# Product of Wv and Wo in four parts, in the passage from layer 1 to layer 2; the norms' weights first

## The chip, the cores and the metric

The kernel runs on one core of a Trainium2 chip. The metric is the time of one execution on the device, in microseconds (us), the median of three runs.

## What is computed

Four layers follow one another on 2048 rows of 256 numbers, each with a residual sum and a layer norm. Layer 2 is attention with the adjacency matrix added to its scores. Layer 3 is multi-head attention with 8 heads. The reference, cut:

```python
x = _layernorm(x + relu(aug @ x @ weight))            # layer 0
x = _layernorm(x + (inc @ x) / edge_degree)           # layer 1
q, k, v = x @ Wq.T + bq, x @ Wk.T + bk, x @ Wv.T + bv # layer 2
x = _layernorm(x + softmax(q @ k.T * scale + adj + adj) @ v)
# layer 3
scores = einsum('hqk,hmk->hqm', q, k) * kd ** (-0.5)
scores = scores + IDENTITY_BIAS * eye - MASK_VAL * (1.0 - adjacency)
x = _layernorm(x + einsum('hqm,hmk,hko->qo', softmax(scores), v, Wo))
```

## The kernel before

The adjacency matrix of the inputs has entries below one, so every edge but the diagonal is masked by 1e16 in layer 3: each row attends to itself only, and layer 3's attention becomes `x @ (Wv Wo)`. The kernel computes this product of the two weights, 256x256 with an inner size of 512, once (`wvo_sb`), and multiplies each row tile by it in layer 2's loop (`mix`). A general path stands behind a flag: the flag is set from counts of full edges and from the squared norms of Wq and Wk (`weight_norms`), which TensorE adds up over the partitions (`totals`).

Rows are worked in 16 tiles of 128. Each engine has its own program, written out by hand, and runs it strictly in that order; semaphores join them. `over_tiles` writes a step for each tile; `s` is the tile's parity. Layer 1's step on TensorE (`step1` in the tensor block) works tile `t` in four quarters `q`: `incidence_sum` is the matmul with the rows, after quarter 0 come the `values` of tile `t-2`, after quarter 2 the two transposes of the normed rows of tile `t-1`, and after quarter 3 `head_columns` for tile `t+2`. From tile 4 (`SPLIT_FROM`) half of the matmuls are in three parts of a rounded type. Step `TILES` and the one after it work no new tile of layer 1: this is the passage. In it stand the first scores of layer 2 (`scores(0, 0, ...)`), the transposes and the values of tile 15, and then, in `step2` with `t == 1`, the sum for the flag, two chunks of scores of tile 1, and the transposes of tile 0's weights (`transpose_weights`), which wait for the exponentials of ScalarE.

The product's operands lie in `stage` (two halves of 512 KB, one for each operand), which the weights for the norms share: one pair is loaded, used, and then the other. Before the change SyncE loads Wv and Wo into it, TensorE multiplies them in tile 2's step, ScalarE copies the result out of PSUM (L786) in its step for tile 3 and issues the loads of Wq and Wk, and it squares and sums these in step `TILES - 2` (L671). The product is 8 matmuls of type float32; the profile shows each of them as two instructions, so 16.

`queries_fold_lo` on VectorE writes the low part of the folded query weights (L1026) from PSUM bank 1; TensorE waits for it (`F["lo"]`) ahead of tile 4's head columns.

Of the kernel before, what the change touches and what calls it, by code (L numbers as in the profile page):

```python
# [25 lines left out]
ACT = mybir.ActivationFunctionType  # L26
AX = mybir.AxisListType

P = 128
N = 2048  # L30
D = 256
TILES = N // P
DC = D // P
# [75 lines left out]
def build(nc, x, xT, adj, adjT, adj_diag, w0, wqT, bq, wkT, bk, wvT, bv, hwk, hwq, hwv, hwvT, hwo, hwo_rows,  # L109
          ident_in, out):  # L110
    with ExitStack() as ctx:
# [113 lines left out]
            psum[:, b, 0:D] for b in (6, 7, 0, 1)]  # L225
        xw_out = [psum[:, 6 + s, 0:D] for s in range(2)]
        branch = [ysum[:, 0, :], ysum[:, 1, :], xn[:, 0, :], xn[:, 1, :]]
        wvo_out = [bank[3][:, c * D:(c + 1) * D] for c in range(DC)]
        totals = bank[2][0:1, 0:4]

        acc_weighted = [wide[:, s, 0:D] for s in range(2)]
# [115 lines left out]
        def _(sp):  # L347
# [51 lines left out]
            for dst, src in later_weights:  # L399
                sp.dma_start(dst, src).then_inc(w_in, 16)  # L400
            sp.wait_ge(col_lo, TILES + 1)
            for s, src in ((0, hwvT), (1, hwo)):
                sp.dma_start(stage[:, s, :], src).then_inc(stage_vo_in, 16)

            def blocks1(t, s):
                if isinstance(t, int) and t < 2:
# [194 lines left out]
        def _(act):  # L601
# [62 lines left out]

            def weight_norms():

                act.wait_ge(L1["signs"], TILES - 1)
                act.wait_ge(stage_qk_in, 32)
                for s in range(2):
                    wait(act, norms_done, s)  # L670
                    nc.scalar.activation(sign_out[:, 0:HK * DC], stage[:, s, :], ACT.Square,  # L671
                                         accum_out=sums[:, 1 + s:2 + s]).then_inc(norms_done, 1)
                act.wait_ge(norms_done, 2)
# [65 lines left out]
            def queries_hi(t, o, q_ps):  # L739
# [2 lines left out]
                nc.scalar.activation(q_hi[:, o, :], q_ps, ACT.Identity, bias=q_bias[:, o:o + 1])\  # L742
                    .then_inc(L2["q_hi"], 1)

            def norm(u, b):

                act.wait_ge(L1["rstd"], u * 3 + 3)
                wait(act, L1["rows"], u - 1)
                wait(act, L1["xT_ps"], u - 1)
                nc.scalar.activation(xn[:, b, :], ysum[:, b, :], ACT.Identity, bias=shift[:, b, :],  # L750
                                     scale=rstd[:, b, :]).then_inc(L1["xn"], 1)

            def step1(t, s):
                if active(t, 3):
                    w = t - 3
                    act.wait_ge(L1["value_ps"], w + 1)
                    nc.scalar.activation(opA_hi[:, w, :], value_out[:, 0:D], ACT.Copy).then_inc(L1["value_hi"], 1)
                    nc.scalar.activation(row_part[:, bass.ds(w, 1)], value_out[:, D:D + 1], ACT.Identity,
                                         bias=row_bias[:, :]).then_inc(L1["row_part"], 1)
                if active(t, 2):  # L760
                    norm(t - 2, s)
                if active(t, 0) and not (isinstance(t, int) and t < 2):
                    signs_of(t, s)
                if active(t, 0, TILES - 2):
                    head_diagonal(t + 2, s)
                if active(t, 2):
                    v = t - 2
                    act.wait_ge(L1["xT_ps"], v + 1)
                    wait(act, L1["value_ps"], v - 1)
                    nc.scalar.activation(keyT_hi[:, :, tile_cols(v)], xT_out1, ACT.Copy).then_inc(L1["key_hi"], 1)  # L770
                if isinstance(t, int) and t == 0:
                    act.wait_ge(L0["xn"], TILES)
                    nc.scalar.activation(rows_hi, X[:, TILES // 2:TILES, :].rearrange("p t d -> p (t d)"), ACT.Copy)\
                        .then_inc(L1["inc_hi"], 1)
                if halved(t):
                    act.wait_ge(L1["inc"], t * 2 + 2)
                    act.wait_ge(L1["acc"], t - 1)
                    nc.scalar.activation(inc_hi[:, s, :], inc[s][:, HALF:N], ACT.Copy).then_inc(L1["inc_hi"], 1)
                if isinstance(t, int) and t == TILES:
                    act.wait_ge(L1["signs"], TILES)  # L780
                    for o in range(DC):
                        queries_hi(0, o, q_first[o])
                if isinstance(t, int) and t == 3:
                    act.wait_ge(wvo_ps, DC)
                    for c in range(DC):
                        nc.scalar.activation(wvo_sb[:, c, :], wvo_out[c], ACT.Copy).then_inc(wvo_ready, 1)  # L786
                    act.wait_ge(wvo_ready, DC)
                    for k, src in ((0, hwq), (1, hwk)):
                        act.dma_start(stage[:, k, :], src).then_inc(stage_qk_in, 16)
                if isinstance(t, int) and t == TILES - 2:  # L790
                    weight_norms()

            over_tiles(act, step1, lag=3, peel=4, tail=2)

# [6 lines left out]
            def step2(t, s):  # L801
                pair = next_pair(t, s)
                last = isinstance(t, int) and t == TILES
                if active(t, 1):
                    for q in range(CHUNKS if last else CHUNKS - 1):
                        weights_hi(t - 1, q)
                if active(t, 2):
                    u = t - 2
                    act.wait_ge(L2["xT_ps"], u + 1)
                    wait(act, L2["mixed"], u - 1)  # L810
                    wait(act, L2["xT_all"], u - 1)
                    nc.scalar.activation(xT_tile[:, s, :, :], xT_out2, ACT.Copy).then_inc(L2["xT"], 1)
                if active(t, 1) and not last:
                    weights_hi(t - 1, CHUNKS - 1)
                if pair is not None:
                    queries_hi(pair, 0, q_out)
                if active(t, 0):
                    act.wait_ge(L2["nmax"], t + 1)
                    wait(act, L2["rsum"], t - 1)
                    nc.scalar.activation(raw[:, s, :], raw[:, s, :], ACT.Exp, bias=nmax[:, s, :],  # L820
                                         accum_out=wsum[:, s, :]).then_inc(L2["exp"], 1)
                if pair is not None:
                    queries_hi(pair, 1, q_out)
# [28 lines left out]
        def _(dve):  # L852
# [176 lines left out]
            def step1(t, s):  # L1029
                if isinstance(t, int) and t == 2:  # L1030
                    values_fold_lo()
                    queries_fold_lo()
                if isinstance(t, int) and t == TILES + 1:
                    full_edges()
                if isinstance(t, int) and t == TILES + 2:
# [22 lines left out]
                if active(t, 1):  # L1058
                    b, u = 1 - s, t - 1
                    dve.wait_ge(L1["acc"], u + 1)  # L1060
                    wait(dve, L1["xn"], u - 1)
                    nc.vector.scalar_tensor_tensor(ysum[:, b, :], acc_weighted[b], redge[:, bass.ds(u, 1)],
                                                   X[:, u, :], ALU.mult, ALU.add).then_inc(L1["y"], 1)
                    statistics(L1, u, b)

            over_tiles(dve, step1, lag=3, peel=4)

# [189 lines left out]
        def _(pe):  # L1257
# [55 lines left out]
            def head_columns(t, s):  # L1313
# [2 lines left out]
                wait(pe, L1["heads"], (t - 1) * 2)  # L1316
                if t == SPLIT_FROM:
                    pe.wait_ge(F["lo"], 3)
                if t == SPLIT_FROM + 1:
                    pe.wait_ge(wvo_ready, DC)  # L1320
                columns = (rc_later if halved(t) else rc_first)[s]
                nc.tensor.matmul(columns, ones[:, :], diag_rc[:, s, :], start=True, stop=True)\
                    .then_inc(L1["rc_ps"], 1)
# [83 lines left out]
            def values(v):  # L1407
# [9 lines left out]
                                            start=False, stop=c == DC - 1)  # L1417
                last.then_inc(L1["value_ps"], 1)

            def step1(t, s):  # L1420
                for q in range(CHUNKS):
                    if q == 1 and isinstance(t, int) and t == TILES:
# [22 lines left out]
                    if active(t, 0):  # L1445
# [6 lines left out]
                        incidence_sum(t, s, q)  # L1452
                        if q == CHUNKS - 1 and active(t, 0, TILES - 2):
                            head_columns(t + 2, s)
                    if q == 0 and active(t, 2):
                        values(t - 2)
                    if q == 0 and isinstance(t, int) and t == 2:
                        pe.wait_ge(stage_vo_in, 32)
                        for c in range(DC):
                            for k in range(HK // P):  # L1460
                                last = nc.tensor.matmul(wvo_out[c], stage[:, 0, k * D + c * P:k * D + (c + 1) * P],
                                                        stage[:, 1, k * D:(k + 1) * D], start=k == 0,
                                                        stop=k == HK // P - 1)
                            last.then_inc(wvo_ps, 1)
                    if q == 2 and active(t, 1):
                        v = t - 1
                        if isinstance(t, int) and t == 1:
# [72 lines left out]
            def step2(t, s):  # L1540
# [9 lines left out]
                if first:  # L1550
# [3 lines left out]
                        .then_inc(totals_done, 1)  # L1554
                    score_chunk(t, s, 0)
                    score_chunk(t, s, 1)
                if weighed:
                    transpose_weights(t - 1, 1 - s, 0)
                    transpose_weights(t - 1, 1 - s, 1)
                if scored and s == 0:  # L1560
                    pe.wait_ge(L2["q_lo"], t + DC)
                if scored and not first:
# [12 lines left out]
                    score_chunk(t, s, 3)  # L1575
                if pair is not None:
                    wait(pe, L2["xT"], t - 1)
                    queries(pair, 0, q_out)
                if active(t, 2):
                    mix(t - 2, s)  # L1580
# [120 lines left out]
```

## Time and profile before

| | us |
|---|---|
| median of 3 runs (lowest, highest) | 510.95 (509.98, 511.87) |
| the profiled execution | 511.17 |
| its span from first to last instruction | 509.3 |
| TensorE busy | 483.7 |
| VectorE busy | 343.1 |
| ScalarE busy | 246.0 |
| GpSimd busy | 134.8 |

All times of instructions are from the span's start. The profile lists TensorE twice: PE is its matmuls, PEld its weight loads, which run ahead of the matmuls. A matmul's end is modelled, so how long a matmul really holds the engine is read from the distance between the starts of two neighbours. The profiled execution is 0.22 us above the median.

### The profile page before, as it was taken

To read this page: it belongs to the slowest core of one execution; us is meant where nothing else is said; L and a number is where in the kernel's file an instruction comes from. 1 tells how busy PE (TensorE), PEld (TensorE's weight loads), DVE (VectorE), ACT (ScalarE), POOL (GpSimd) and SP (SyncE) were. 2 spreads that over 40 slices of the span, in tenths; PEclk is the share of its full clock that TensorE was granted. 3 is DMA by queue.
4 is the path that set the end of the run, shared out by engine and by line. 5 is a ranking of instruction groups with operands and counts; after the bars stand their busy time and mean duration, and the time that the engine had idled before them with its cause. 6 is when DMAs were issued, how large, how long until landed. Compare 5 with 4: busy or idle time off the path is not lost.

```text
span 509.3 us, 9440 instructions
## 1 busy us (share of the span) xinstructions
PE 483.7 (95%) x3254; PEld 447.1 (88%) x3254; DVE 343.1 (67%) x667; ACT 246.0 (48%) x369; POOL 134.8 (26%) x278
## 2 busy tenths in 40 slices
PE   2989999999999999999988999999999999999992
PEld 1888999999888999999967999999989999999891
DVE  2678888799876888988454564555666455566643
ACT  4667777768454665757425323343433334243230
POOL 1211221044264565565410111101111110111112
PEclk9989999999999999999989999999999999999997
DMA  8999999970435343344202211222221122222000
GB/s 294 369 393 383 381 393 395 412 300 1 155 105 189 133 166 134 116 164 155 93 0 84 83 30 66 94 93 93 93 67 51 68 93 93 93 93 76 30 10 25
DMA packets 27313, 77.20 MB, mean 152 GB/s; under 512 B 1936, under 2 KB 18576, under 8 KB 20368
## 3 DMA queue, kind: packets, MB, share of 16 engines
q1 hardware_dynamic: 26432, 75.12, 40.7%
q10 hardware_dynamic: 848, 1.64, 1.0%
q8 instruction: 21, 0.34, 0.3%
q14 instruction: 12, 0.10, 0.1%
HBM read 74.66 MB, written 2.10 MB: 151 GB/s over the span
## 4 chain that ended last, share of the span: by engine, by line
PE 85%; DMA 7%; DVE 3%; ACT 2%; issue 1%; POOL 1%; SPq 1%; POOLq 0%; DVEq 0%
PE psum L1341 13%; PE psum L1497 6%; PE psum L1498 6%; PE psum L1499 6%; PE psum L1401 6%; PE psum L1402 6%; PE psum L1403 6%; DMA column_pairs<-adjT_dram 5%; PE psum L1485 5%; PE psum L1274 3%; PE psum L1278 3%; PE psum L1276 3%; PE psum L1520 3%; PE psum L1339 2%; PE psum L1337 2%; PE psum L1338 2%
## 5 line engine op out<-in xcount | busy, mean ns | idle before, releaser
L799 ACT ACTIVATE part_hi<-psum 128x512 fp32r<-128x512 f32 x64 | 36.7, 597 | 88.1 <-PE psum L1485 87.6
L1497 PE MATMUL psum<-opA_hi,part_hi 128*128 128x256 f32 x256 | 75.6, 295 | 0.3 <-DVE ysum L1091 0.3
L1341 PE MATMUL psum<-X,incidences 128*128 128x256 f32 x320 | 74.7, 379 | 0.1
L1498 PE MATMUL psum<-opA_lo,part_hi 128*128 128x256 f32 x256 | 72.3, 283 | 0.0
L1499 PE MATMUL psum<-opA_hi,part_lo 128*128 128x256 f32 x256 | 72.3, 283 | 0.0
L1341 PEld LDWEIGHTS psum<-X,incidences 128*128 128x128 f32 x320 | 58.3, 190 | 7.1 <-ACT X L685 0.5
L1274 PE MATMUL psum<-opA_hi,keyT_hi 128*128 128x256 f32 x192 | 58.1, 302 | 3.1 <-DVE opA_lo L877 3.1
L1278 PE MATMUL psum<-opA_hi,keyT_lo 128*128 128x256 f32 x192 | 55.0, 287 | 0.0
L1276 PE MATMUL psum<-opA_lo,keyT_hi 128*128 128x256 f32 x192 | 54.9, 286 | 0.0
L1401 PE MATMUL psum<-keyT_hi,q_hi 128*128 128x512 f32 x128 | 54.9, 429 | 0.0
L1402 PE MATMUL psum<-keyT_lo,q_hi 128*128 128x512 f32 x128 | 50.9, 398 | 0.0
L1403 PE MATMUL psum<-keyT_hi,q_lo 128*128 128x512 f32 x128 | 50.8, 397 | 0.0
L1497 PEld LDWEIGHTS psum<-opA_hi,part_hi 128*128 128x128 f32 x256 | 49.0, 191 | 1.0 <-DVE ysum L1091 0.6
L1498 PEld LDWEIGHTS psum<-opA_lo,part_hi 128*128 128x128 f32 x256 | 49.0, 191 | 0.4
L1499 PEld LDWEIGHTS psum<-opA_hi,part_lo 128*128 128x128 f32 x256 | 49.0, 191 | 0.0
L1083 DVE TENSOR_TENSOR part_lo<-psum,part_hi 128x512 fp32r<-128x512 f32 x64 | 43.3, 678 | 7.9 <-ACT part_hi L799 7.7
L489 POOL TENSOR_TENSOR veps<-mv,ln_eps_row 128x1 f32<-128x1 f32 x16 | 3.1, 192 | 166.7 <-DVE mv L913 166.7
L1008 DVE CUSTOM_DVE_ANT_0 raw<-psum,raw 128x512 f32<-128x512 f32 x64 | 42.5, 682 | 4.0 <-PE psum L1403 4.0
L820 ACT ACTIVATE raw<-raw,nmax 128x2048 f32<-128x2048 f32 x16 | 32.1, 2006 | 25.9 <-DVE nmax L1116 25.8
L1274 PEld LDWEIGHTS psum<-opA_hi,keyT_hi 128*128 128x128 f32 x192 | 37.6, 196 | 4.8 <-DVE keyT_lo L863 3.0
L863 DVE TENSOR_TENSOR keyT_lo<-column_pairs,keyT_hi 128x1536 fp32r<-128x1536 f32 x15 | 26.4, 1758 | 17.5 <-ACT keyT_hi L622 17.5
L1276 PEld LDWEIGHTS psum<-opA_lo,keyT_hi 128*128 128x128 f32 x192 | 37.5, 195 | 0.4
(192 smaller groups left out, 1194.5 us busy)
## 6 DMA issues: line engine op xcount, KB each, us to landing
raw<-adjT_dram SPq DMA_DIRECT2D x16, 1024.0 KB, 4.8
raw<-adj_dram SPq DMA_DIRECT2D x16, 1024.0 KB, 4.8
column_pairs<-adjT_dram SPq DMA_DIRECT2D x7, 1536.0 KB, 12.4
X<-adj_dram SPq DMA_DIRECT2D x8, 1024.0 KB, 12.2
incidences<-adj_dram SPq DMA_DIRECT2D x8, 1024.0 KB, 12.8
X<-adjT_dram SPq DMA_DIRECT2D x2, 1024.0 KB, 10.8
X<-x_dram SPq DMA_DIRECT2D x2, 1024.0 KB, 10.8
incidences<-adjT_dram SPq DMA_DIRECT2D x2, 1024.0 KB, 8.5
```

The lines of the kernel that those rows point to most:

```text
L1008: nc.vector.tensor_tensor_reduce(out=part, in0=wide[:, q, :], in1=part, scale=2.0, scalar=LOWEST, op0=ALU.add, op1=ALU.max, accum_out=mx[: ...
L1083: nc.vector.tensor_tensor(part_lo[:, q, :], bank[q % 2][:, :], f32(part_hi[:, q, :]), ALU.subtract).then_inc(L2["w_lo"], 1)
L1274: nc.tensor.matmul(acc0[i], keyT_hi[:, s, cols], opA_hi[:, j, :], start=j == 0 and i % 2 == 0, stop=False, skip_group_check=True)
L1276: nc.tensor.matmul(acc0[i], keyT_hi[:, s, cols], opA_lo[:, j, :], start=False, stop=False, skip_group_check=True)
L1278: return nc.tensor.matmul(acc0[i], keyT_lo[:, s, cols], opA_hi[:, j, :], start=False, stop=j == TILES - 1, skip_group_check=True)
L1341: last = nc.tensor.matmul(acc_weighted[s], inc[s][:, j * P:(j + 1) * P], X[:, j, :], start=j == 0, stop=j == TILES - 1)
L1401: nc.tensor.matmul(wide[:, q, :], q_hi[:, c, cols], keyT_hi[:, c, keys], start=c == 0, stop=False)
L1402: nc.tensor.matmul(wide[:, q, :], q_hi[:, c, cols], keyT_lo[:, c, keys], start=False, stop=False)
L1403: last = nc.tensor.matmul(wide[:, q, :], q_lo[:, c, cols], keyT_hi[:, c, keys], start=False, stop=c == DC - 1)
L1497: nc.tensor.matmul(attended, hi, opA_hi[:, j, :], start=j == 0, stop=False)
L1498: nc.tensor.matmul(attended, hi, opA_lo[:, j, :], start=False, stop=False)
L1499: last = nc.tensor.matmul(attended, lo, opA_hi[:, j, :], start=False, stop=j == TILES - 1)
```

## The change

The product is computed in four parts, of 1, 3, 1 and 3 matmuls, all in the passage: one ahead of tile 15's transposes and three behind them (the first 128 rows of the result, now in PSUM bank 1), one ahead of the transposes of tile 0's weights and three behind the eighth of them (the other 128 rows, in bank 3). ScalarE copies each half by itself (`mix_weights`). The two pairs of weights change places: SyncE loads Wq and Wk first, ScalarE squares and sums them in its step for tile 3, and then issues the loads of Wv and Wo. Three waits for the copies are new on TensorE, and one (ahead of tile 5's head columns) is gone. VectorE's `queries_fold_lo` moves from the start of tile 2's step to its end.

```diff
-        wvo_out = [bank[3][:, c * D:(c + 1) * D] for c in range(DC)]
+        wvo_out = [bank[1][:, 0:D], bank[3][:, D:2 * D]]
...
-            for s, src in ((0, hwvT), (1, hwo)):
-                sp.dma_start(stage[:, s, :], src).then_inc(stage_vo_in, 16)
+            for s, src in ((0, hwq), (1, hwk)):
+                sp.dma_start(stage[:, s, :], src).then_inc(stage_qk_in, 16)
...
             def weight_norms():
-                act.wait_ge(L1["signs"], TILES - 1)
+                act.wait_ge(L1["signs"], SPLIT_FROM)
...
+            def mix_weights(c):
+                act.wait_ge(wvo_ps, c + 1)
+                nc.scalar.activation(wvo_sb[:, c, :], wvo_out[c], ACT.Copy).then_inc(wvo_ready, 1)
...
+                if isinstance(t, int) and t == TILES + 2:
+                    mix_weights(0)
...
                 if isinstance(t, int) and t == 3:
-                    act.wait_ge(wvo_ps, DC)
-                    for c in range(DC):
-                        nc.scalar.activation(wvo_sb[:, c, :], wvo_out[c], ACT.Copy).then_inc(wvo_ready, 1)
-                    act.wait_ge(wvo_ready, DC)
-                    for k, src in ((0, hwq), (1, hwk)):
-                        act.dma_start(stage[:, k, :], src).then_inc(stage_qk_in, 16)
-                if isinstance(t, int) and t == TILES - 2:
                     weight_norms()
+                    for k, src in ((0, hwvT), (1, hwo)):
+                        act.dma_start(stage[:, k, :], src).then_inc(stage_vo_in, 16)
...
+                        if isinstance(t, int) and t == 1 and q == 2:
+                            mix_weights(1)
                         weights_hi(t - 1, q)
...
                 if isinstance(t, int) and t == 2:
                     values_fold_lo()
-                    queries_fold_lo()
...
                     statistics(L1, u, b)
+                if isinstance(t, int) and t == 2:
+                    queries_fold_lo()
...
-                if t == SPLIT_FROM + 1:
-                    pe.wait_ge(wvo_ready, DC)
...
+            def mix_weights(c, parts):
+                for k in parts:
+                    last = nc.tensor.matmul(wvo_out[c], stage[:, 0, k * D + c * P:k * D + (c + 1) * P],
+                                            stage[:, 1, k * D:(k + 1) * D], start=k == 0, stop=k == HK // P - 1)
+                if parts[-1] == HK // P - 1:
+                    last.then_inc(wvo_ps, 1)
...
+                    if q == 0 and isinstance(t, int) and t == TILES + 1:
+                        mix_weights(0, range(1, HK // P))
                     if q == 0 and active(t, 2):
                         values(t - 2)
-                    if q == 0 and isinstance(t, int) and t == 2:
+                    if q == 2 and isinstance(t, int) and t == TILES:
                         pe.wait_ge(stage_vo_in, 32)
-                        for c in range(DC):
-                            for k in range(HK // P):
...
+                        mix_weights(0, range(1))
...
                     score_chunk(t, s, 1)
+                    mix_weights(1, range(1))
                 if weighed:
                     transpose_weights(t - 1, 1 - s, 0)
+                    if first:
+                        pe.wait_ge(wvo_ready, 1)
                     transpose_weights(t - 1, 1 - s, 1)
+                if first:
+                    mix_weights(1, range(1, HK // P))
...
                     wait(pe, L2["xT"], t - 1)
+                    if first:
+                        pe.wait_ge(wvo_ready, DC)
                     queries(pair, 0, q_out)
```

The order of the instructions shows where this lands. First TensorE in tile 2's step, before the change: the last two matmuls of tile 0's values (L1415, L1416), the product, and the next quarter of tile 2.

```order
L1415 MATMUL psum<-wv_lo,keyT_hi 128x258
L1416 MATMUL psum<-wv_hi,keyT_lo 128x258
L1461 MATMUL psum<-stage 128x256 [waits stage_vo_in]
L1461 MATMUL psum<-stage 128x256 x7
L1341 MATMUL psum<-X,incidences 128x256 x4
```

The same place now (lines are three higher): the quarter follows the values at once.

```order
L1418 MATMUL psum<-wv_lo,keyT_hi 128x258
L1419 MATMUL psum<-wv_hi,keyT_lo 128x258
L1344 MATMUL psum<-X,incidences 128x256 x4
L1344 MATMUL psum<-X,incidences 128x256 [waits l1_inc]
```

TensorE in the passage, before: the last matmul of the first scores, tile 15's two transposes (L1472), and the first of its values (L1414).

```order
L1403 MATMUL psum<-keyT_hi,q_lo 128x512
L1472 MATMUL psum<-ident,xn 128x128 [waits l1_key_lo,l1_xn]
L1472 MATMUL psum<-ident,xn 128x128
L1414 MATMUL psum<-wv_hi,keyT_hi 128x258 [waits l1_value_lo,l1_key_lo]
```

And now: one matmul of the product (L1426) stands ahead of the transposes, three behind.

```order
L1406 MATMUL psum<-keyT_hi,q_lo 128x512
L1426 MATMUL psum<-stage 128x256 [waits stage_vo_in]
L1480 MATMUL psum<-ident,xn 128x128 [waits l1_key_lo,l1_xn]
L1480 MATMUL psum<-ident,xn 128x128
L1426 MATMUL psum<-stage 128x256 x3
L1417 MATMUL psum<-wv_hi,keyT_hi 128x258 [waits l1_value_lo,l1_key_lo]
```

The second half of the product on TensorE now, at the transposes of tile 0's weights (L1493, L1485 before), which waited for l2_exp and, from the ninth on, for l2_w_lo before too:

```order
L1426 MATMUL psum<-stage 128x256
L1493 MATMUL psum<-ident,raw 128x128 [waits l2_exp]
L1493 MATMUL psum<-ident,raw 128x128 x3
L1493 MATMUL psum<-ident,raw 128x128 [waits wvo_ready]
L1493 MATMUL psum<-ident,raw 128x128 x3
L1426 MATMUL psum<-stage 128x256 x3
L1493 MATMUL psum<-ident,raw 128x128 [waits l2_w_lo]
```

Here the product's matmuls are in two places, and the fifth transpose has a wait of its own.

## Rows read from the trace of the kernel before

**Rows 1.** The page: busy time by engine, and TensorE's granted clock in 40 slices.

```profile
PE 483.7 (95%) x3254; PEld 447.1 (88%) x3254; DVE 343.1 (67%) x667; ACT 246.0 (48%) x369; POOL 134.8 (26%) x278
PEclk9989999999999999999989999999999999999997
```

**Rows 2.** Busy time by stage: layer 1's loop (columns: stretch, its length, engines, clock, DMA).

```profile
160.00:240.00 80.00, 80.00 (x530) 75.22 (x528) 70.97 (x98) 51.24 (x85) 45.40 (x73) 1.00 0.37 134
```

**Rows 3.** Timeline of the weight loads, tiles 2 and 3 (columns: start, us, instruction).

```profile
146.47 0.19 PEld L1416 LDWEIGHTS psum<-wv_hi,keyT_lo 128*128 128x128 f32 x1
146.59 3.33 PEld L1461 LDWEIGHTS psum<-stage 128*128 128x128 f32 x16
149.94 3.43 PEld L1341 LDWEIGHTS psum<-X,incidences 128*128 128x128 f32 x16
...
161.46 0.36 PEld L1472 LDWEIGHTS psum<-ident,xn 128*128 128x128 f32 x2
```

**Rows 4.** Timeline of the weight loads, the passage (in brackets: idle before, its releaser).

```profile
257.55 0.19 PEld L1403 LDWEIGHTS psum<-keyT_hi,q_lo 128*128 128x128 f32 x1
258.40 0.20 PEld L1472 LDWEIGHTS psum<-ident,xn 128*128 128x128 f32 x2 [0.66 <-ACT xn L750]
260.16 0.19 PEld L1414 LDWEIGHTS psum<-wv_hi,keyT_hi 128*128 128x128 f32 x1 [1.56 <-DVE keyT_lo L1046]
...
263.50 0.33 PEld L1401 LDWEIGHTS psum<-keyT_hi,q_hi 128*128 128x128 f32 x1
263.92 0.20 PEld L1402 LDWEIGHTS psum<-keyT_lo,q_hi 128*128 128x128 f32 x1
264.16 0.19 PEld L1403 LDWEIGHTS psum<-keyT_hi,q_lo 128*128 128x128 f32 x1
...
265.41 0.09 PEld L1553 LDWEIGHTS psum<-sums,ones 128*1 128x1 f32 x2 [0.37 <-DVE opA_lo L1052]
...
269.00 0.86 PEld L1485 LDWEIGHTS psum<-ident,raw 128*128 128x128 f32 x8 [0.83 <-ACT raw L820]
271.06 0.42 PEld L1485 LDWEIGHTS psum<-ident,raw 128*128 128x128 f32 x4 [1.21 <-DVE part_lo L1083]
```

**Rows 5.** Busy time and granted clock in stretches of the passage.

```profile
258.40:260.16 1.76, 0.44 (x2) 0.20 (x3) 0.87 (x3) 0.39 (x1) 0.73 (x1) 1.00 0.00 0
260.16:263.90 3.74, 3.71 (x12) 3.18 (x13) 1.10 (x4) 0.54 (x2) 0.00 (x0) 0.54 0.00 0
...
269.00:272.00 3.00, 2.02 (x14) 1.73 (x15) 1.68 (x3) 1.33 (x3) 0.00 (x0) 1.00 0.02 5
```

**Rows 6.** The chain that ended last, in order of time, in the passage.

```profile
257.75 0.61 ACT xn L750
258.40 0.45 PE psum L1472 x2
258.87 0.39 ACT keyT_hi L770
...
259.63 0.42 DVE opA_lo L1052
```

**Rows 7.** Timeline of ScalarE, tile 3's step, and the norms in step TILES - 2.

```profile
154.03 0.38 ACT L770 ACTIVATE keyT_hi<-psum 128x256 fp32r<-128x256 f32 x1 [2.93 <-PE psum L1472]
154.31 0.66 ACT L786 ACTIVATE wvo_sb<-psum 128x256 f32<-128x256 f32 x2
...
155.37 0.45 ACTq L789 DMA_DIRECT2D stage<-hwk_dram  x1
158.53 0.39 ACT L757 ACTIVATE opA_hi<-psum 128x256 f32 x1 [3.57 <-PE psum L1416]
...
239.05 1.04 ACT L671 ACTIVATE sign_out<-stage 128x1024 bf16<-128x1024 f32 x1
```

**Rows 8.** Timeline of VectorE, tiles 2 and 3.

```profile
138.77 0.68 DVE L1026 SCALAR_TENSOR_TENSOR m_lo<-psum,m_hi 128x512 fp32r<-128x512 f32 x1
...
154.45 0.42 DVE L1046 TENSOR_TENSOR keyT_lo<-psum,keyT_hi 128x256 fp32r<-128x256 f32 x1 [3.92 <-ACT keyT_hi L770]
```

**Rows 9.** Timeline of ScalarE, layer 2's first weights.

```profile
271.76 0.60 ACT L799 ACTIVATE part_hi<-psum 128x512 fp32r<-128x512 f32 x1 [0.98 <-PE psum L1485]
```

More of the change, by code:

```diff
@@ L1454, in step1 @@
                             head_columns(t + 2, s)
+                    if q == 0 and isinstance(t, int) and t == TILES + 1:
+                        mix_weights(0, range(1, HK // P))
                     if q == 0 and active(t, 2):
                         values(t - 2)
-                    if q == 0 and isinstance(t, int) and t == 2:
+                    if q == 2 and isinstance(t, int) and t == TILES:
                         pe.wait_ge(stage_vo_in, 32)
-                        for c in range(DC):
-                            for k in range(HK // P):
[L1461 to L1464, printed above, removed]
+                        mix_weights(0, range(1))
                     if q == 2 and active(t, 1):
```

## The prediction

> **What bounds the kernel now.** I read the page first: TensorE is busy for 95% of the span, VectorE for 67%, ScalarE for 48% [rows 1]. So the questions are where TensorE waits, and where it does work that could lie in such waits. The granted clock is full (2.4 GHz) nearly throughout; of the few slices below, one, the 21st, lies in the passage [rows 1]. The busy times by stage say that in layer 1's loop TensorE is never idle, 80.00 of 80 us, while VectorE has 9 us of idle time and ScalarE 29 [rows 2]. An instruction of TensorE in layer 1 therefore costs its whole time, provided the others keep up. In the timeline of the weight loads the reader finds the product in tile 2 with no idle time before or behind it [rows 3], and then five waits in the passage: 0.66 us for the normed rows of tile 15, 1.56 us for the low parts ahead of the last values, 0.37 us ahead of the flag's sum, 0.83 us for the exponentials, and 1.21 us for the first low part of the weights [rows 4]. Together that is 4.63 us. Right behind the second wait the clock falls: it is 1.00 while TensorE waits and 0.54 in the mean from 260.16 to 263.90 [rows 5].
>
> **What is removed.** The first of the product's 16 weight loads starts at 146.59, and the next load of tile 2 at 149.94, 3.35 us later [rows 3]. A load runs ahead of its matmul by 0.1 us more or less, so the matmuls take 3.4 us, between 3.3 and 3.5; for one of 16 it is 0.21 us. Everything on TensorE moves up by that, if the others follow. VectorE waits 3.92 us for tile 1's keys [rows 8], and ScalarE waits 2.93 us for their transposes and later 3.57 us for values [rows 7]: all three are waits for TensorE that the product stretches. The two values (L757) and the keys (L770) come 3.4 us earlier, and the waits shrink without a new one.
>
> **What ScalarE gets in tile 3's step.** Two copies go (0.66 us), two squares with their sums come; at the old place one takes 1.04 us [rows 7], its sum's readout comes to it, so 2.4 us is my estimate for both. The two DMA issues stay there in number (0.45 us the longer one) with other addresses. Work: keys at 151.1 instead of 154.03 (its 2.93 us of idle time are used up before the full 3.4 us are), squares to some 154.0, issues to 154.9. The values that ScalarE takes next are ready 3.4 us before 158.53, at 155.1 [rows 7]. That leaves 0.2 us. The work is hidden by the 2.93 + 3.57 us of waits. If it were not, the values and the norm of tile 2, next in ScalarE's queue, would come late by the excess, and then tile 2's transposes on TensorE. These started at 161.46 [rows 3]; the norm ran behind the values of 158.53 and their row part and was done some 1 us later, near 159.6, so an excess of up to 1.9 us still costs nothing. The weights they read were loaded by SyncE long before, and Wv's and Wo's new loads, issued near 155, have 100 us to land. SyncE issues as many bytes at the same place as before. The norms' removal from step TILES - 2 gives ScalarE 2.4 us at 239.05 [rows 7], where TensorE never waits for it [rows 2]: nothing.
>
> **VectorE.** L1026 (0.68 us, [rows 8]) moves behind tile 1's statistics. Tile 3's incidences then start some 0.3 to 0.7 us later, but 3.92 us of idle time follow them, of which 0.5 us remain once TensorE is 3.4 us ahead. TensorE needs this low part ahead of tile 4's columns, at the end of tile 2's step; the 3.43 us of loads from 149.94 on, now 3.4 us earlier, still lie between [rows 3]. It costs nothing; without that cover 0.7 us.
>
> **What is added in the passage.** One matmul of the product is two instructions, 0.43 us; three are six, 1.28 us, at 0.2125 us each. Against the waits [rows 4]:
> - part 1, 0.43 us in 0.66 us: fits, 0.23 us over;
> - part 2, 1.28 us in 1.56 us: fits, 0.28 us over. The wait's end does not hang on TensorE: it is the chain transposes, keys' high part on ScalarE, low parts on VectorE until 260.05 [rows 6];
> - part 3, 0.43 us in 0.83 us: fits;
> - part 4, 1.28 us in 1.21 us: 0.07 us too long, and with the turn of the queue I take 0.15 us.
>
> The second copy on ScalarE (0.39 us by [rows 7], half of the pair is 0.33 us) stands ahead of the third part of the weights, in 0.98 us of idle time [rows 9]; it comes some 0.1 us late, and VectorE has two chunks of scores to mask before it asks for that part. The first copy falls into ScalarE's long idle time before the exponentials. The waits for the copies are over before TensorE gets there. The bound below is no cost at all, the one above is that every part is paid beyond its wait by as much again as a single instruction, 4 times 0.2 = 0.8 us.
>
> **The clock.** The fall comes after two waits, 0.66 us and 1.56 us, with only two short transposes between: in 1.76 us TensorE was busy for 0.44 [rows 5]. Later 2.02 us of 3.00 were busy, with waits of 0.83 and 1.21 us, and the clock stayed at 1.00 [rows 5]. With parts 1 and 2 in the waits, 0.2 to 0.3 us of idle time are left in each, much less than in the stretch that did not lose the clock. I expect no fall. At half clock (1.2 GHz) a score's matmul took 263.92 - 263.50 = 0.42 us, at full clock 264.16 - 263.92 = 0.24 us [rows 4]. Six such matmuls ran at half clock, 6 x 0.18 = 1.1 us; of the six values before them, with half the columns, some five did, 5 x 0.09 = 0.4 us. So 1.5 us come back, between 0 and 1.6 us. Behind it, scores, masks, maxima and exponentials form one chain that starts with those scores, so the gain is passed on.
>
> A rule of the Trainium skill speaks against counting on this. "TensorE: Matmul & The Clock Gate", Part 1: The HAM clock gate, says that the monitor that sets the clock runs freely and is not reset by a kernel's start, so that the same idle time may cost one execution its clock and not another. By it the fall of the profiled execution need not be in every run, and the gain against the median would lie anywhere from 0 to 1.5 us. The profile is one execution and can't say.
>
> **The sum.** From the profiled execution, 511.17 - 3.4 + 0.15 - 1.5 = 506.4 us; it is 0.22 us above the median, so 506.2 us for the median.
>
> **Rivals.**
> - *The clock falls all the same* (0.15), or the runs before mostly had none: 510.95 - 3.4 + 0.15 = 507.7 us. For it: the waits of 1.21 us and 0.83 us remain in part, and the three runs before differ by 1.9 us, more than the fall costs. Against it: the passage is nearly filled.
> - *The parts don't fit* (0.06): the upper bound, 0.8 us, and some of it ahead of the values, where the chain of [rows 6] waits: 507.0 to 507.6 us with the clock kept. Against it are the five measured waits, whose ends come from other engines.
> - *Layer 1 gives nothing back* (0.04): another engine is as late as TensorE at tile 3 or 4. Then 3.4 us are lost and 1.5 us won: 510.95 - 1.5 = 509.5 us. The 3.92 us of VectorE's wait and the 9 us in the loop speak against it [rows 2, 8].
> - *Slower or equal* (0.03): the clock falls ahead of the parts, so that the product runs at half clock. It then takes 2 x 3.4 = 6.8 us in waits of 4.26 us (the four concerned), 2.5 us over; with as much lost again around it as the fall costs now (1.5 us), 510.95 - 3.4 + 2.5 + 1.5 = 511.6 us. It decides once both together pass 3.4 us. The full clock until 260.16 speaks against it [rows 5].
>
> **Chances and range.** The forecast has 0.72. About 0.5% (2.6 us) is what a measurement can tell from no change, so faster by more means below 508.4 us: the forecast, most of the first rival and of the second, 0.88. Within it: the third and the rest, 0.09. Slower 0.03. The range holds the forecast with the runs' own spread of 1 us below it and takes in the first two rivals above: 505.1 to 508.3 us.
>
> **What would show it.** In the profile after: tile 2's quarter follows the values at once, at 146.6; the transposes of tile 15 wait 0.2 to 0.3 us near 255; the values of tile 15 likewise, at 256.8; the granted clock in the 21st slice is 1.0, and the scores' distance stays near 0.23 us; the transposes of the weights wait 0.4 us for the exponentials and none for the low part; the span is near 504.5 us. What would make it wrong: a half clock in the passage, or a wait on TensorE for ScalarE between 150 and 160 us.

## The result and the profile after

| | before | changed |
|---|---|---|
| median of 13 runs (lowest, highest), us | 512.15 (509.53, 514.33) | 508.39 (506.18, 510.13) |
| the profiled execution, us | 511.17 | 506.98 |
| its span, us | 509.3 | 505.2 |
| mean granted clock in it | 0.987 | 0.993 |

The changed kernel takes 0.9931 of the time before, with an interval of 0.9913 to 0.9948: faster by 3.76 us, where 4.75 was forecast. The median of 508.39 us lies 0.09 us above the range of 505.1 to 508.3. The direction held; the gain fell 1.0 us short.

The page of the changed kernel, busy time by engine and the clock in 40 slices:

```profile
PE 479.3 (95%) x3254; PEld 443.7 (88%) x3254; DVE 344.4 (68%) x667; ACT 246.1 (49%) x369; POOL 133.2 (26%) x278
PEclk9999999999999999999999999999999999999997
```

As many instructions as in [rows 1], and TensorE busy for 4.4 us less. The digit 8 of the 21st slice has gone, and so has that of the third, far from the change. What runs at half clock counts for more busy time, and the two falls are most of the 4.4 us: in b_look3 below, an execution of the kernel before with neither of them, TensorE is busy for 479.7 us. The busy time therefore does not show the gain; the waits and the distances do.

The timeline of the weight loads, tile 2, changed kernel:

```profile
146.72 0.19 PEld L1419 LDWEIGHTS psum<-wv_hi,keyT_lo 128*128 128x128 f32 x1
146.84 3.33 PEld L1344 LDWEIGHTS psum<-X,incidences 128*128 128x128 f32 x16
150.19 0.36 PEld L1480 LDWEIGHTS psum<-ident,xn 128*128 128x128 f32 x2
```

The quarter follows the values with no wait, where [rows 3] had 3.35 us of product. From the first load of layer 1 to tile 15's transposes the kernel before takes 129.11 us (129.29 to 258.40), this one 125.65 (129.54 to 255.19): 3.46 us less. So no other engine took any of it back there. ScalarE in tile 3's step:

```profile
150.82 0.38 ACT L777 ACTIVATE keyT_hi<-psum 128x256 fp32r<-128x256 f32 x1 [0.38 <-PE psum L1480]
151.10 1.05 ACT L671 ACTIVATE sign_out<-stage 128x1024 bf16<-128x1024 f32 x1
...
152.27 1.06 ACT L671 ACTIVATE sign_out<-stage 128x1024 bf16<-128x1024 f32 x1
...
153.45 0.34 ACTq L793 DMA_DIRECT2D stage<-hwvT_dram  x1
153.83 0.45 ACTq L793 DMA_DIRECT2D stage<-hwo_dram  x1
155.32 0.39 ACT L762 ACTIVATE opA_hi<-psum 128x256 f32 x1 [1.90 <-PE psum L1419]
```

The norms are over at 153.4 and the second DMA issue at 154.3; the values come at 155.32. The 1.90 us in brackets are counted from the last norm, so that the issues lie in them, and 1.0 us are left behind those. It is what remains of the wait of 3.57 us in [rows 7]. VectorE in the same step, behind its moved instruction:

```profile
147.50 2.01 DVE L941 TENSOR_TENSOR incidences<-raw,XT_low 128x1024 f32<-128x1024 f32 x1
...
150.68 1.74 DVE L941 TENSOR_TENSOR incidences<-raw,XT_low 128x1024 f32<-128x1024 f32 x1
152.34 0.41 DVE L1049 TENSOR_TENSOR keyT_lo<-psum,keyT_hi 128x256 fp32r<-128x256 f32 x1
```

The two steps of the incidences took 1.23 and 1.22 us before; why they are slower is not shown. The wait of 3.92 us in [rows 8] is gone: ScalarE had written the keys by 151.20, and VectorE takes them at 152.34.

The weight loads in the passage, changed kernel (in brackets: idle before, its releaser):

```profile
254.56 0.41 PEld L1426 LDWEIGHTS psum<-stage 128*128 128x128 f32 x2
255.19 0.20 PEld L1480 LDWEIGHTS psum<-ident,xn 128*128 128x128 f32 x2 [0.21 <-ACT xn L755]
255.36 1.17 PEld L1426 LDWEIGHTS psum<-stage 128*128 128x128 f32 x6
256.95 0.19 PEld L1417 LDWEIGHTS psum<-wv_hi,keyT_hi 128*128 128x128 f32 x1 [0.43 <-DVE keyT_lo L1049]
...
260.66 0.09 PEld L1561 LDWEIGHTS psum<-sums,ones 128*1 128x1 f32 x2 [0.36 <-DVE opA_lo L1055]
...
263.45 0.42 PEld L1426 LDWEIGHTS psum<-stage 128*128 128x128 f32 x2
264.24 0.86 PEld L1493 LDWEIGHTS psum<-ident,raw 128*128 128x128 f32 x8 [0.37 <-ACT raw L824]
265.07 1.17 PEld L1426 LDWEIGHTS psum<-stage 128*128 128x128 f32 x6
266.31 0.52 PEld L1493 LDWEIGHTS psum<-ident,raw 128*128 128x128 f32 x4
266.80 0.19 PEld L1404 LDWEIGHTS psum<-keyT_hi,q_hi 128*128 128x128 f32 x1
```

Against [rows 4] the wait for the normed rows shrinks from 0.66 to 0.21 us, that for the values' low parts from 1.56 to 0.43, that for the exponentials from 0.83 to 0.37, and the 1.21 us ahead of the ninth transpose are gone. What must be read here is the distance between the instructions on either side of a wait: transposes to values are 1.76 us apart (255.19 to 256.95), exactly as before (258.40 to 260.16), and the first to the ninth transpose of the weights 2.07 us, before 2.06. The product runs inside these distances. The stretches of the passage with their clock, changed kernel:

```profile
255.19:256.95 1.76, 1.74 (x9) 1.23 (x8) 0.87 (x3) 0.38 (x1) 0.73 (x1) 1.00 0.00 0
256.95:260.66 3.71, 3.67 (x19) 2.89 (x20) 2.14 (x7) 0.81 (x3) 0.00 (x0) 1.00 0.00 0
```

From the values to the flag's sum it takes 3.71 us at full clock; before it was 5.25 us (260.16 to 265.41), with half the clock in most of it [rows 5]. That is 1.54 us, the 1.5 of the forecast. In this pair of executions layer 1 and the passage thus gave what was forecast. From the first load of layer 1 to the load of the last attention matmul the kernel before takes 368.51 us (129.29 to 497.80) and the changed one 363.62 (129.54 to 493.16), 4.89 us less, which is 3.46 + 1.54 - 0.11 (the 0.11 is part 4, see e_none). The spans of the pair differ by only 4.1 us, because in this execution the changed kernel begins layer 1 0.25 us later and takes 0.54 us longer behind the last attention matmul. The medians differ by less still. What the pair shows and the medians do not is the question for the experiments.

### The profile page after: what moved, and what is told of

The parts are those of the page before. It is cut to its first block, busy times and chain, and to the rows that moved or that the text cites. A ratio compares the mean times of both kernels' runs of the same rounds, so it can differ in the third digit from the quotient of the medians.

```text
span 505.2 us, 9440 instructions
## 1 busy us (share of the span) xinstructions
PE 479.3 (95%) x3254; PEld 443.7 (88%) x3254; DVE 344.4 (68%) x667; ACT 246.1 (49%) x369; POOL 133.2 (26%) x278
## 4 chain that ended last, share of the span: by engine, by line
PE 87%; DMA 6%; DVE 2%; SPq 1%; issue 1%; ACT 1%; POOL 1%; POOLq 0%; DVEq 0%
PE psum L1344 13%; PE psum L1505 6%; PE psum L1506 6%; PE psum L1507 6%; PE psum L1404 6%; PE psum L1405 6%; PE psum L1406 6%; PE psum L1493 6%; DMA column_pairs<-adjT_dram 5%; PE psum L1279 3%; PE psum L1283 3%; PE psum L1281 3%; PE psum L1528 3%; PE psum L1342 2%; PE psum L1340 2%; PE psum L1341 2%
```

## The experiments

Two theories. **The fall by chance:** each step costs and gives what was said, but the clock falls in the passage only in some executions of the kernel before, so that its 1.54 us count only by their share. **A hidden cost:** the fall is in most executions, and something else takes 1 us back (a part of the product beyond its wait, the fifth transpose's wait, ScalarE's or VectorE's moved work). The stretch from the first load of layer 1 to the load of the last attention matmul, measured in each profile, tells them apart: all instructions of TensorE that the change moves lie in it. Where several kernels are named together they ran on the same chip with the same runs of the kernel before.

### The changed kernel again (a_again), no edit

> The changed kernel once more, unaltered. Theory 1 (the mechanism is the forecast one, and falls of the clock that come in some executions and not in others decide the rest): ratio to before 0.991 to 0.994, and the executions of this kernel fall into groups by their mean granted clock, about 2 us of span apart for each 0.006 of clock. Theory 2 (a fixed loss of about 1 us somewhere in the changed kernel): the spans scatter around one value whatever their clock.

Measured: 507.93 us against 511.44 (29 runs), ratio 0.9926 (0.9897 to 0.9954), 3.51 us. Its profile has no fall in the passage. The gain stands in a second set of runs, and again lies below 4.75 us. The stretch from layer 1's first load to the last attention matmul takes 363.63 us in its profile, 363.62 in the first one. The runs fall into groups as theory 1 expected: of the 20 runs of the changed kernel so far the ten with a mean clock of 0.988 or less have a mean span of 506.7 us, the five with 0.993 or more 504.5. But within the first group the spans still differ by 2.5 us, and the mean clock does not tell where the falls lie.

### The removal alone (e_short)

Of the kernel before; the product keeps 4 of its 16 instructions:

```diff
-                            for k in range(HK // P):
+                            for k in range(1):
```

> The kernel before with the product in tile 2 cut to the first of its four inner parts (4 of 16 instructions stay, so 12 x 0.2125 = 2.55 us go; the product's value is not the reference's). Nothing else moves and the passage stays as it is. If layer 1 gives back what is removed: 2.55 us faster (ratio 0.995). If another engine is as late as TensorE there: 0 to 1 us.

Measured: 508.89 us, ratio 0.9947 (0.9923 to 0.9971), 2.55 us less. Its weight loads in tile 2:

```profile
146.46 0.74 PEld L1461 LDWEIGHTS psum<-stage 128*128 128x128 f32 x4
147.22 3.43 PEld L1341 LDWEIGHTS psum<-X,incidences 128*128 128x128 f32 x16
```

The stretch to tile 15's transposes takes 126.51 us, 2.60 less than before: 0.217 us for each of 12 instructions, and 3.46 / 16 = 0.216 for those of the change. With ScalarE's and VectorE's work left where it was, an instruction gives as much as with it moved. The moves cost nothing. It leaves out three quarters of the product, so its result is not the reference's.

### The waits filled, nothing removed (e_fill)

Of the kernel before; four float32 matmuls more, whose result nobody reads, where parts 1 and 2 stand in the changed one:

```diff
+                    if q == 2 and isinstance(t, int) and t == TILES:
+                        pe.wait_ge(stage_qk_in, 32)
+                        nc.tensor.matmul(bank[1][:, 0:D], stage[:, 0, 0:P], stage[:, 1, 0:D], start=True, stop=False)
...
+                    if q == 0 and isinstance(t, int) and t == TILES + 1:
+                        for k in range(1, HK // P):
+                            nc.tensor.matmul(bank[1][:, 0:D], stage[:, 0, k * D:k * D + P], stage[:, 1, k * D:(k + 1) * D],
+                                             start=False, stop=k == HK // P - 1)
```

> The kernel before with four further float32 matmuls, whose result nobody reads, in the first two waits of the passage, where the changed kernel has parts 1 and 2. Theory A (the clock falls in the passage in every execution before, and the filling keeps it): 1.5 us faster (ratio 0.997), clock 1.00 from 260 to 264. Theory B (the fall comes in some executions only): 0 to 1 us faster in the median, though this profile may have none. Slower only if the parts overflow: up to 0.4 us.

```profile
257.55 0.41 PEld L1471 LDWEIGHTS psum<-stage 128*128 128x128 f32 x2
258.17 0.20 PEld L1480 LDWEIGHTS psum<-ident,xn 128*128 128x128 f32 x2 [0.21 <-ACT xn L750]
258.34 1.17 PEld L1457 LDWEIGHTS psum<-stage 128*128 128x128 f32 x6
259.94 0.19 PEld L1414 LDWEIGHTS psum<-wv_hi,keyT_hi 128*128 128x128 f32 x1 [0.43 <-DVE keyT_lo L1046]
```

Measured: 511.14 us, ratio 0.9987 (0.9967 to 1.0008). The matmuls stand in the waits as in the changed kernel, and the clock stays full. If every execution had lost 1.5 us to the fall, they would have come back here. The medians give 0.3 us, the ratio 0.7 us, with an interval that reaches to 1.7. So the share looks small, but these runs alone do not rule out the whole. Up to the last attention matmul its profile takes 366.98 us, 1.53 less than the profile before with its fall.

### The waits left open, the removal kept (e_late)

Of the changed kernel; all eight matmuls in one piece, behind the eight transposes of tile 0's weights, the copies behind them, and both results in bank 3:

```diff
-                    mix_weights(1, range(1))
...
                 if first:
-                    mix_weights(1, range(1, HK // P))
+                    pe.wait_ge(stage_vo_in, 32)
+                    for c in range(DC):
+                        mix_weights(c, range(HK // P))
```

> The changed kernel with all eight matmuls of the product behind the eight transposes of tile 0's weights, and the passage's first two waits open as before. Of 3.4 us only 1.2 us lie in a wait, so it stands 2.2 us behind the changed kernel if the clock plays no part, and 3.7 us (1.5 us more) if the open waits cost the clock each time: 1.2 us faster than before or level with it (ratio 0.998 or 1.000).

```profile
263.51 0.86 PEld L1488 LDWEIGHTS psum<-ident,raw 128*128 128x128 f32 x8 [0.84 <-ACT raw L824]
264.33 3.32 PEld L1426 LDWEIGHTS psum<-stage 128*128 128x128 f32 x16
267.68 0.36 PEld L1488 LDWEIGHTS psum<-ident,raw 128*128 128x128 f32 x2
```

Measured: 511.13 us, ratio 0.9994 (0.9975 to 1.0013). From the first to the ninth transpose it takes 4.17 us instead of 2.07: with only the wait of 1.21 us to lie in, 2.1 us of the product are paid. This shows from the other side that the four waits hide the parts. The median lost 3.2 us against the changed kernel's second median, 1.1 more than these 2.1. Its profile does not show the 1.1: from layer 1's first load to the last attention matmul it takes 365.79 us, 2.2 more than the changed kernel, which is the product's excess. Both of its first two waits are open (0.67 and 1.57 us), and yet the clock did not fall. The mean granted clock of its 12 runs is lower (0.986, against 0.990 in the seven of the changed kernel), so some of them had more falls; where, a run without a profile does not tell. The two open waits would make 0.4 us of the 1.1 by the share found below; the rest stays open.

### The kernel before, four more profiles (b_look1 to b_look4), no edit

> The kernel before, unaltered, one more look. Theory A (the waits of 0.66 and 1.56 us take the clock each time): granted clock 0.5 for 3.4 us behind tile 15's values, 5.25 us from these values to the flag's sum. Theory B (chance decides in each execution): full clock and 3.7 us in some of the looks.

The others were to be read as this one:

> The same again: by theory A 5.25 us from tile 15's values to the flag's sum, by theory B either 5.25 or 3.7 us.

> The same again: by theory A 5.25 us from tile 15's values to the flag's sum, by theory B either 5.25 or 3.7 us.

> The same again: by theory A 5.25 us from tile 15's values to the flag's sum, by theory B either 5.25 or 3.7 us. With the profiles so far (one of three with open waits had a fall) theory B expects one or two falls in the four looks.

Measured: 511.0, 511.84, 508.92 and 510.02 us, spans of 509.1, 509.9, 507.0 and 508.1. Only the first has the fall in the passage. The stretches from the transposes to the values and from there on, b_look1 (columns: stretch, length, PE, PEld, DVE, ACT, POOL, clock, DMA):

```profile
258.02:259.79 1.77, 0.44 (x2) 0.20 (x3) 0.87 (x3) 0.38 (x1) 0.73 (x1) 1.00 0.00 0
259.79:263.50 3.71, 3.68 (x12) 3.23 (x13) 1.10 (x4) 0.54 (x2) 0.00 (x0) 0.54 0.00 0
```

and the same two in b_look3:

```profile
257.74:259.50 1.76, 0.43 (x2) 0.20 (x3) 0.87 (x3) 0.39 (x1) 0.73 (x1) 1.00 0.00 0
259.50:263.20 3.70, 3.67 (x18) 2.89 (x18) 2.14 (x7) 0.54 (x2) 0.00 (x0) 1.00 0.00 0
```

The first rows read alike: the same waits, the same 0.4 us of work between them. Behind them one execution has half the clock and gets 12 matmuls done, the other has it all and does 18 in the same time. In b_look2 and b_look4 the values and the flag's sum are 3.70 us apart too, at full clock. With e_short and e_late, whose two waits are open as well, there are seven profiles: two with the fall, five without; of the kernel before alone it is two of five. The share of 2 in 7 makes 0.44 us of the 1.54, that of 2 in 5 0.62. So few profiles fix the share poorly: a true share anywhere from 4% to 71% fits 2 in 7 at the usual 95%, which is 0.06 to 1.1 us. What they do show is that the fall is not in every execution.

All else is the same each time. From layer 1's first load to the last attention matmul the kernel before takes 368.51 us in the two profiles with the fall and 366.96 to 366.99 in the three without.

### Parts 2 and 4 left out (e_none)

```diff
                     if q == 0 and isinstance(t, int) and t == TILES + 1:
-                        mix_weights(0, range(1, HK // P))
+                        pass
...
                 if first:
-                    mix_weights(1, range(1, HK // P))
+                    pass
```

> The changed kernel with six of the product's eight matmuls left out (parts 2 and 4; the two that stay make a value that is not the reference's). If the waits hide the product, as the forecast says, nothing is gained: the profile's stretches from tile 15's transposes to the values (1.76 us) and from the first to the third transposes of tile 0's weights (2.07 us) stay, and the ratio is that of the changed kernel, 0.993, or a little above it where the open waits cost the clock in one execution of four. If the parts cost something, up to 2.5 us more are gained (ratio 0.988).

```profile
254.80 0.20 PEld L1479 LDWEIGHTS psum<-ident,xn 128*128 128x128 f32 x2 [0.20 <-ACT xn L755]
256.56 0.19 PEld L1417 LDWEIGHTS psum<-wv_hi,keyT_hi 128*128 128x128 f32 x1 [1.56 <-DVE keyT_lo L1049]
...
263.85 0.86 PEld L1492 LDWEIGHTS psum<-ident,raw 128*128 128x128 f32 x8 [0.38 <-ACT raw L824]
265.92 0.42 PEld L1492 LDWEIGHTS psum<-ident,raw 128*128 128x128 f32 x4 [1.21 <-DVE part_lo L1088]
266.30 0.19 PEld L1404 LDWEIGHTS psum<-keyT_hi,q_hi 128*128 128x128 f32 x1
```

Measured: 506.41 us against 511.05, ratio 0.9917 (0.9884 to 0.995). Without the six matmuls the waits are whole again, 1.56 and 1.21 us, and the distances are those of the changed kernel: 1.76 us, and 2.07 us from the first to the ninth transpose. Only what follows the ninth differs: the next scores come 0.38 us behind it, in the changed kernel 0.49. So part 4 costs 0.11 us, part 2 nothing. The ratio is within the interval of the changed kernel's, but its own interval is wide and would leave room for a cost of 1 us. The traces do not: from layer 1's first load to the last attention matmul e_none takes 363.50 us, the changed kernel 363.62 to 363.67 in its four profiles. Without the fall the kernel before takes 366.97, and 366.97 - 3.46 + 0.11 = 363.62, so that nothing is left there for a hidden cost. In this stretch the change gives 3.3 us, and 1.54 more where the kernel before has the fall.

What follows the last attention matmul is not settled as firmly. It takes 11.3 to 12.3 us in the five profiles of the kernel before and 11.9 to 13.6 in the four of the changed one. The edits of the kernel before, e_short and e_fill, take 13.4 and 14.0 us, e_none and e_warm 11.6 and 11.7, so chance explains it, as no instruction there was changed; that the order of the two groups is chance is not shown.

### The changed kernel twice more (a_look1, a_look2), and with its last waits filled (e_warm)

In e_warm TensorE gets matmuls whose result nobody reads in the two last waits of the kernel, 20 ahead of the last transposes and 3 ahead of the last product with `wvo_sb`:

```diff
+            def keep_busy(n):
+                for _ in range(n):
+                    nc.tensor.matmul(bank[0][:, 0:D], part_hi[:, 3, 0:P], opA_hi[:, 15, :], start=True, stop=True)
...
+                if isinstance(t, int) and t == TILES + 1:
+                    keep_busy(20)
...
+                if isinstance(t, int) and t == TILES + 1:
+                    keep_busy(3)
                 if active(t, 2):
                     mix(t - 2, s)
```

> The changed kernel with 20 matmuls whose result nobody reads in TensorE's last wait of 3 us, and 3 more ahead of the last product. If the scatter at the end of the kernel (2.0 to 3.2 us from the last transposes to the end of the last product) is a clock that falls in that wait, this stretch is 2.0 to 2.1 us and the median is 0 to 0.8 us under the changed kernel's; if not, nothing changes. Slower by 0.1 us per matmul only if they outlast the wait.

> The changed kernel, one more look: if the filled waits keep the clock in every execution, 3.7 us from tile 15's values to the flag's sum here too, as in its two profiles so far; falls elsewhere (near 28 us, near 123 us, at the end) may come.

> The same once more: 3.7 us from tile 15's values to the flag's sum, and a fall elsewhere or none.

Measured: a_look1 507.67 us and a_look2 508.11, spans of 505.8 and 506.2, no fall in the passage in either. e_warm: 506.28 us against 511.05, ratio 0.9906 (0.9873 to 0.9939). The last matmuls of TensorE in a_look2:

```profile
495.87 0.49 PE L1516 MATMUL psum<-ident,xn 128*128 128x128 f32 x2 [2.94 <-DVE xn L922]
496.83 2.08 PE L1528 MATMUL psum<-wvo_sb,xT_tile 128*128 128x256 f32 x4 [0.47 <-ACT xT_tile L816]
```

and in e_warm:

```profile
492.87 2.56 PE L1550 MATMUL psum<-opA_hi,part_hi 128*128 128x256 f32 x20
...
495.98 0.44 PE L1516 MATMUL psum<-ident,xn 128*128 128x128 f32 x2 [0.55 <-DVE xn L922]
496.17 0.60 PE L1550 MATMUL psum<-opA_hi,part_hi 128*128 128x256 f32 x3
496.89 1.13 PE L1528 MATMUL psum<-wvo_sb,xT_tile 128*128 128x256 f32 x4
```

Behind the wait of 2.94 us the last product takes 2.08 us in a_look2, and 1.30, 1.47 and 1.68 in the changed kernel's other profiles; in e_warm 1.13. From the last transposes to the end of that product it is 2.04 us there, as expected. But e_none, with its wait open, also had 1.13, so one profile does not show that the filling did it. The mean span of e_warm's six runs is 504.9 us, that of 22 runs of the changed kernel 506.1. It has the lowest median of all, but it is not shown to be faster than the changed kernel: the intervals of the ratios overlap.

## Why the prediction was right and wrong

- **What is removed, 3.4 us:** right. The stretch lost 3.46 us, and e_short gives the same per instruction.
- **ScalarE in tile 3's step, hidden:** right, with more room than was said: 1.0 us behind the issues and not 0.2. ScalarE was done at 154.3 instead of 154.9, as the pair of norms took 2.3 us with its sums and the issues 0.8, and the values came at 155.3 instead of 155.1.
- **VectorE's move, nothing:** right in effect. But the 0.5 us of idle time that the sum left are not there: VectorE comes to tile 1's keys 1.1 us late. TensorE asks for them only at 154.09 us, 1.3 us after VectorE has written them, and this cover the prediction did not count.
- **Parts 1 to 3 in the waits:** right, to 0.01 us; e_late shows what the waits are worth, 2.1 us.
- **Part 4, 0.15 us:** right; it is 0.11.
- **The clock, 1.5 us:** this step failed. The price of a fall, 1.5 us, is right (1.54 in the pair). But the sum took it from one profile and counted it whole, as if the kernel before paid it in every execution. It paid it in two of its five profiles, and in two of seven with the edits that leave the same waits open. With 2 in 7 the sum is 3.46 + 0.44 - 0.11 = 3.8 us, against the measured 3.76 and 3.51. The same idle time cost one execution its clock and not another, as b_look1 and b_look3 show. The Trainium skill, "TensorE: Matmul & The Clock Gate", Part 1: The HAM clock gate, states that the monitor runs freely and is not reset by a kernel's start; that the same waits may therefore cost one execution the clock and not another was the prediction's own conclusion from it, and the traces agree. I had written it down, with the consequence of a gain between 0 and 1.5 us, and left the forecast at the upper end. The rival that gave it a chance of 0.15 in the form that the runs before mostly had none is the one that came true. It gave 507.7 us, a gain of 3.25, to which the share of about 0.4 comes.
- **The base:** the runs before gave 510.95 us in three runs, 512.15 in 13, these three among them, and later 511.44 in 29 and 511.05 in 12. Of the 2.2 us between 506.2 and 508.39, 1.2 are this and 1.0 the clock. No term of the sum stood for it; three runs between 509.98 and 511.87 do not fix a median to 1 us. Either alone would have left the time inside the range: 506.2 + 1.2 = 507.4 and 506.2 + 1.0 = 507.2 us. It took both to pass its upper end, and that by 0.09 us.

The runs with the fewest falls check the rest. Of 42 runs of the kernel before that came with their span and clock, ten had a mean clock of 0.993 or more, with a mean span of 507.86 us; of 22 of the changed kernel five, with 504.50. The difference, 3.36 us, meets the 3.3 us that the profiles show without the fall; as the spans in each group still scatter by 1.1 us, so close an agreement is in part luck. Over all of them the mean spans are 509.58 and 506.12, 3.47 us apart. That would leave 0.1 us for the clock in the passage, where the profiles give 0.4; but the standard error of the 3.47, worked out from the scatter of the spans, is 0.3 us, so the runs fix this share no better than the profiles do. Whether the filled waits keep it for good is not settled: none of the six profiles with both filled had the fall (four of the changed kernel, e_fill and e_warm), which at a chance of 2 in 7 would happen by luck in 13 of 100 cases. e_none, with the first filled and the second open, had none either.

## What to carry to other kernels

Work of an engine that is never idle is worth its whole time if it fits into that engine's waits elsewhere; measure the distance between the instructions on either side of the wait, and split the work so that each part is shorter than its wait. A fall of the clock behind a short wait in one profile need not be a fixed cost: take several profiles of the unchanged kernel, and count its price times its share. Compare, besides the medians, a stretch between two instructions that encloses the change: here it repeats to 0.05 us from profile to profile but for the fall, where the whole times scatter by several us.

## What the runs showed of the hardware

The clock fell in places that no change touched. In b_look2 it fell at 123 us, behind the folding of the biases, whose matmuls have one or two columns. The stretches there in b_look2 (same columns as above):

```profile
121.50:123.00 1.50, 1.50 (x15) 1.47 (x14) 1.12 (x5) 0.86 (x2) 0.64 (x3) 1.00 0.00 0
123.00:126.50 3.50, 3.50 (x18) 3.50 (x18) 2.91 (x4) 3.50 (x8) 1.08 (x3) 0.51 0.02 5
```

TensorE counts as busy for all of the 1.50 us ahead of the fall. Layer 1 began at 130.50 there, against 128.6 to 129.5 in the other profiles. Here a full busy share in the profile did not keep the clock.

Where a fall costs nothing: six of the 14 profiles have one near 28 to 32 us, and layer 1 starts at 129.05 us in their mean; at 129.00 in the seven with neither that fall nor the one at 123 us.

The end scatters by more than the fall in the passage. From the last attention matmul to the end of the span the 14 profiles take 11.3 to 14.0 us. Two pieces of it vary most: the last product on TensorE, 1.13 us at full clock to 2.08 at half, and the time from the last instruction of VectorE to the end, in which only the last output is written, 3.3 to 5.2 us.
